# Deeper pipelines in the second norm's node stage and in the relation stage, with row values loaded as broadcasts

## The diff under test

In `n3`, TensorE's products are read one to two steps later: `v` and `h` have three banks instead of two, `vt` and `h2t` four buffers, `h2` and `first_edge` six. In `e3` the turned tile has two banks, the message sum four, `part` and `run` four buffers and `by_rel` three; reads come one to three steps later. `kind` and `keep` are now loaded to all 128 partitions by a broadcast load each, and VectorE reads them from SBUF; the two products with the row of ones and their two banks are gone. TensorE's program in both stages, VectorE's in `e3` and GpSimd's in `n3` are written out instead of looped.

```diff
+AHEAD = 6
+def kind_values_of(scratch, i):
+    return scratch["col_tab"].rearrange("s a c -> s (a c)")[bass.ds(i, 1), ROWS:2 * ROWS].rearrange(
+        "a c -> (a c)").partition_broadcast(P)
...
     with Phase(nc, "n3") as ph:
-        vt, vt_ready = ph.made("vt", [D, ROWS])
+        vt, vt_ready = ph.made("vt", [D, ROWS], 4)
-        h2, h2_ready = ph.made("h2", [P, TILES, D], 4)
-        first_edge, first_edge_ready = ph.made("first_edge", [P, TILES], 4, I32)
-        scattered = ph.dma_sems("scattered")
+        h2, h2_ready = ph.made("h2", [P, TILES, D], AHEAD)
+        first_edge, first_edge_ready = ph.made("first_edge", [P, TILES], AHEAD, I32)
+        scattered = ph.dma_sems("scattered", AHEAD)
-        h2t, h2t_ready = ph.made("h2t", [D, TILES, P])
+        h2t, h2t_ready = ph.made("h2t", [D, TILES, P], 4)
-        ps_v, ps_h, ps_o = ph.banks("v"), ph.banks("h"), ph.banks("o")
+        ps_v, ps_h = ([ph.ps(f"{n}{u}") for u in range(3)] for n in ("v", "h"))
+        ps_o = ph.banks("o")
...
     with Phase(nc, "e3") as ph:
-        kind, kind_in = ph.loaded("kind", [1, 2, ROWS], BF16)
-        keep, keep_in = ph.loaded("keep", [1, 2, ROWS], BF16)
+        kind, kind_in = ph.loaded("kind", [P, ROWS], BF16)
+        keep, keep_in = ph.loaded("keep", [P, ROWS], BF16)
-        part, part_ready = ph.made("part", [P, TILES, D])
+        part, part_ready = ph.made("part", [P, TILES, D], 4)
-        by_rel, by_rel_ready = ph.made("by_rel", [D, RELS, ROWS])
+        by_rel, by_rel_ready = ph.made("by_rel", [D, RELS, ROWS], 3)
-        run, run_ready = ph.made("run", [D, ROWS])
+        run, run_ready = ph.made("run", [D, ROWS], 4)
-        ps_t, ps_y, ps_k = ph.ps("t"), ph.ps("y"), ph.ps("k")
-        ps_m, ps_r = ph.banks("m"), ph.banks("r")
+        ps_t, ps_r = ph.banks("t"), ph.banks("r")
+        ps_m = [ph.ps(f"m{u}") for u in range(4)]
...
-                    sp.dma_start(flat(at(kind, u)), col_values_of(scratch, j)).then_inc(at(kind_in, u), 16)
-                j = i - 7
+                    sp.dma_start(at(kind, u)[:, :], kind_values_of(scratch, j)).then_inc(at(kind_in, u), 16)
+                j = i - 8
...
-                    sp.dma_start(flat(at(keep, u - 7)), col_values_of(scratch, j)).then_inc(at(keep_in, u - 7), 16)
+                    sp.dma_start(at(keep, u)[:, :], keep_values_of(scratch, j)).then_inc(at(keep_in, u), 16)
...
         @block.gpsimd
-                j = i - 11
+                j = i - 14
...
         @block.vector
-                        ins = dve.scalar_tensor_tensor(at(by_rel, u - 5)[:, r, :], flat(ps_y), float(r),
-                                                       at(part_t, u - 5)[:, :], ALU.is_equal, ALU.mult)
+                        ins = dve.scalar_tensor_tensor(at(by_rel, u - 6)[:, r, :], at(kind, u - 6)[:, :], float(r),
+                                                       at(part_t, u - 6)[:, :], ALU.is_equal, ALU.mult)
...
-                    dve.tensor_tensor_scan(at(run, u - 8)[:, :], flat(ps_k), at(msg, u - 8)[:, :], before,
+                    dve.tensor_tensor_scan(at(run, u - 10)[:, :], at(keep, u - 10)[:, :], at(msg, u - 10)[:, :], before,
                                            ALU.mult, ALU.add).then_inc(run_ready, 1)
...
-            run_steps(dve, body, S, 8, 12)
+            each_step(body, S, 10)
...
         @block.tensor
-                    pe.matmul(flat(ps_k), k.ones_row[:, :], at(keep, u - 7)[:, 0, :], start=True, stop=True
-                              ).then_inc(keep_done, 1)
...
-                    pe.matmul(flat(ps_y), k.ones_row[:, :], at(kind, u)[:, 1, :], start=True, stop=True
-                              ).then_inc(type_done, 1)
-            run_steps(pe, body, S, 9, 12)
+            each_step(body, S, 11)
```

More of the change, by code:

```diff
@@ L1992, in body @@
                     sp.dma_start(at(ut, u)[:, :], cols_of(scratch["ut"], i)).then_inc(at(ut_in, u), 16)
[L1993 to L1996, removed]
+                j = i - 2
+                if live(j, S):
+                    if begun(j - 4):
+                        sp.wait_ge(x2_ready, j - 3)
+                    sp.dma_start(flat(at(x1, j)), rows_of(scratch["x1"], j)).then_inc(at(x1_in, j), 16)
+                j = i - 10
                 if live(j, S):
                     sp.wait_ge(own_ready, j + 1)
-                    sp.dma_start(rows_of(scratch["sum"][0:size.rows, :], j), flat(at(own, u - 5))
-                                 ).then_inc(at(own_out, u - 5), 16)
-            each_step(body, S, 5)
+                    sp.dma_start(rows_of(scratch["sum"][0:size.rows, :], j), flat(at(own, j))
+                                 ).then_inc(at(own_out, j), 16)
+            each_step(body, S, 10)
             for u in range(SLOTS):
@@ L2006, in _, with body @@
         def _(pool):
[L2007 to L2017, removed]
+            def body(j, u):
+                pool.wait_ge(first_edge_ready, j + 1)
+                pool.wait_ge(h2_ready, j + 1)
+                pool.sem_inc(pool_turn, 1)
+                scatter(pool, scratch["at_first"], at(h2, j), at(first_edge, j), size.rows - 1, at(scattered, j))
+            each_step(body, S, 0)
+            for u in range(AHEAD):
+                pool.wait_ge(scattered[u], len(range(u, S, AHEAD)) * TILES * 16)
         @block.scalar
@@ L2023, in body @@
             def body(i, u):
[L2024 to L2030, removed]
+                j = i - 7
                 if live(j, S):
                     act.wait_ge(h2_turned, j + 1)
[L2033 to L2036, removed]
+                    if begun(j - 4):
+                        act.wait_ge(own_done, j - 3)
+                    act.activation(at(h2t, j)[:, :, :], at(ps_h, j)[:, :, :], ACT.Copy).then_inc(h2t_ready, 1)
+                if live(i, S):
+                    act.wait_ge(at(ut_in, i), moved(i, i))
+                    if begun(i - 4):
+                        act.wait_ge(turned_back, i - 3)
+                    act.activation(at(vt, i)[:, :], at(ut, i)[:, :], ACT.Identity, bias=k.bn2_shift[:, :],
+                                   scale=k.bn2_scale[:, :]).then_inc(vt_ready, 1)
+                j = i - 4
                 if live(j, S):
@@ L2039, in body @@
                     if not stays(j):
[L2040 to L2046, removed]
+                        act.dma_start(rows_of(scratch["x2"], j), flat(at(x2, j))).then_inc(at(x2_out, j), 16)
+                    if begun(j - AHEAD):
+                        act.wait_ge(h2_turned, j - AHEAD + 1)
+                        act.wait_ge(at(scattered, j), j // AHEAD * TILES * 16)
+                    norm.apply(act, at(h2, j), home(x2, held, j), ACT.Relu, j, j).then_inc(h2_ready, 1)
+                j = i - 3
                 if live(j, S):
-                    norm.std_of(act, k, j, u - 1)
-            each_step(body, S, 3)
+                    norm.std_of(act, k, j, j)
+            each_step(body, S, 7)
             for u in range(SLOTS):
@@ L2069, in body @@
                     for t in range(TILES):
-                        ins = pe.matmul(at(ps_o, u - 3)[:, t, :], at(h2t, u - 3)[:, t, :], k.w_center_cat[:, :],
-                                        start=True, stop=True)
+                        ins = pe.matmul(at(ps_o, j)[:, t, :], at(h2t, j)[:, t, :], k.w_center_cat[:, :], start=True,
+                                        stop=True)
                     ins.then_inc(own_done, 1)
-                j = i - 2
+                if live(i, S):
+                    pe.wait_ge(vt_ready, i + 1)
+                    if begun(i - 3):
+                        pe.wait_ge(x2_ready, i - 2)
+                    for t in range(TILES):
+                        ins = pe.transpose(at(ps_v, i)[:, t, :], at(vt, i)[:, t * P:(t + 1) * P], k.ident[:, :])
+                    ins.then_inc(turned_back, 1)
+                j = i - 4
                 if live(j, S):
                     pe.wait_ge(h2_ready, j + 1)
-                    if begun(j - 2):
-                        pe.wait_ge(h2t_ready, j - 1)
+                    if begun(j - 3):
+                        pe.wait_ge(h2t_ready, j - 2)
                     for t in range(TILES):
-                        ins = pe.transpose(at(ps_h, u)[:, t, :], at(h2, u - 2)[:, t, :], k.ident[:, :])
+                        ins = pe.transpose(at(ps_h, j)[:, t, :], at(h2, j)[:, t, :], k.ident[:, :])
                     ins.then_inc(h2_turned, 1)
-            run_steps(pe, body, S, 3)
+            each_step(body, S, 7)
         @block.vector
@@ L2087, in body @@
             def body(i, u):
-                if live(i - 2, S):
-                    norm.scale_of(dve, i - 2, u - 2, h2_ready)
-                j = i - 1
+                j = i - 4
+                if live(j, S):
+                    norm.scale_of(dve, j, j, h2_ready)
+                j = i - 9
+                if live(j, S):
+                    dve.wait_ge(own_done, j + 1)
+                    if begun(j - 4):
```

(102 more changed lines are left out.)

5 lines of the change are left out of this document (2 added, 3 removed).

## The program it belongs to

```python
def _batchnorm(h, gamma, beta): ...
h = _batchnorm(h + ff, bn2_g, bn2_b)          # end of layer 1
x = x + h
h = jnp.maximum(_layernorm(x, axis=-1), 0.0)  # input of layer 2
proj_center_node = node_attr @ W_center_node  # then @ its half of W_concat_node
...
h = jnp.maximum(_layernorm(x, axis=-1), 0.0)  # input of layer 3
for r in range(weight.shape[0]):              # 8 relations
    rel_mask = (edge_type == r).astype(x.dtype)
    transformed = x @ weight[r]
    msgs = transformed[src] * rel_mask[:, None]
    sums = jax.ops.segment_sum(msgs, dst, num_segments=N)
    counts = jax.ops.segment_sum(rel_mask, dst, num_segments=N)
    mean = jnp.where(counts[:, None] > 0, sums / jnp.maximum(counts, 1.0)[:, None], 0.0)
    out = out + mean
return out + bias
```

## The kernel as it stood

| | |
|---|---|
| median of three runs | 5542.25 us |
| profiled execution: time, span | 5555.1 us, 5553.3 us |
| mean granted TensorE clock | 0.848 |
| busy, share of the span: TensorE, VectorE, ScalarE, GpSimd | 69%, 70%, 35%, 55% |
| node stage, first and last scatter begin at | 2716.41 and, of those seen, 3220.05 us |
| node stage, 2900 to 3180 us: busy TensorE, VectorE, ScalarE, GpSimd | 162.92, 154.43, 164.99, 213.64 us (218 scatters) |
| relation stage, first gather and last scatter begin at | 4298.4 and 5349.6 us |
| relation stage, 4900 to 5300 us: busy TensorE, VectorE, ScalarE, GpSimd | 345.97, 316.38, 125.92, 303.76 us (303 transfers) |
| relation stage, wait of GpSimd ahead of its first scatter | 14.77 us |
| relation stage, last waits of GpSimd for `res` | 1.14, 3.58, 3.58, 3.14, 3.15, 2.93 us |

### Its profile

The page is one execution under the profiler, slowest core; times in us unless marked ns, Lnnn a source line. Parts: engine busy times, 40 slices in busy tenths (PEclk is TensorE's granted clock), DMA queues, the critical chain, the costliest instruction groups (busy, mean ns, idle before and its releaser), DMA issues. The chain is left out here.

```text
span 5553.3 us, 76132 instructions
## 1 busy us (share of the span) xinstructions
PE 3833.0 (69%) x16966; PEld 2539.6 (46%) x16966; DVE 3883.3 (70%) x12531; ACT 1957.7 (35%) x4351; POOL 3048.6 (55%) x2764
## 2 busy tenths in 40 slices
PE   2777643332799986699765568788565788888830
PEld 1555433332477775544455456676422343333310
DVE  4766658884588876866655556666498887878756
ACT  1555523331122222356555522222165333333310
POOL 3666627776776600000377768888600677777730
PEclk7999965555899999999877788999799899999965
DMA  8666657774566627966676667777598111111149
GB/s 290 146 140 145 143 150 233 215 213 148 176 182 181 180 57 233 309 201 210 211 227 218 213 139 130 129 130 130 106 348 305 35 33 37 40 42 44 44 157 369
DMA packets 912553, 921.52 MB, mean 166 GB/s; under 512 B 164711, under 2 KB 615031, under 8 KB 912111
## 3 DMA queue, kind: packets, MB, share of 16 engines
q1 hardware_dynamic: 528378, 525.51, 32.9%
q10 hardware_dynamic: 251957, 246.40, 13.1%
q0 software_dynamic: 131904, 146.31, 12.6%
HBM read 525.03 MB, written 426.96 MB: 171 GB/s over the span
## 5 line engine op out<-in xcount | busy, mean ns | idle before, releaser
L684 POOL DMA_INDIRECT at_first_table<-n_h,n_first_edge x784 | 807.6, 1030 | 1119.1 <-ACT n_h L292 786.5
L2582 PE MATMUL e_m<-e_by_rel,rel_w 128*128 128x512 f32 x1568 | 726.3, 618 | 0.0
L676 POOL DMA_INDIRECT e_xs<-x_table,e_idx x392 | 376.8, 961 | 421.0 <-DMA e_idx<-idx_table 301.9
L676 POOL DMA_INDIRECT e_x<-x,e_idx x392 | 406.5, 1037 | 246.6 <-DMA e_idx<-idx_table 123.2
L676 POOL DMA_INDIRECT e_hs<-h_table,e_idx x392 | 421.7, 1076 | 175.5 <-issue 109.0
L2496 DVE SCALAR_TENSOR_TENSOR e_by_rel<-e_y,e_part_t 128x512 f32<-128x512 f32 x784 | 476.2, 678 | 33.5 <-PE e_y L2597 25.6
L684 POOL DMA_INDIRECT rel_sum_table<-e_res,scat_placed x392 | 406.5, 1037 | 149.7 <-issue 117.1
L2582 PEld LDWEIGHTS e_m<-e_by_rel,rel_w 128*128 128x128 f32 x1568 | 305.2, 200 | 351.8 <-issue 351.8
L964 PE MATMUL n_m<-n_mean,n_pick 128*128 128x129 f32 x784 | 204.1, 441 | 347.7 <-DVE n_pick L1029 347.7
L268 ACT ACTIVATE e_norm_std<-e_norm_moments,eps 128x4 f32<-128x4 f32 x196 | 58.3, 297 | 981.7 <-DVE e_norm_moments L260 981.7
L292 ACT ACTIVATE n_h<-n_x,n_norm_shift,n_norm_rstd 128x128 f32<-128x128 f32 x684 | 280.7, 482 | 317.7 <-issue 245.8
(11 more groups left out here) (398 smaller groups left out, 10123.6 us busy)
## 6 DMA issues: line engine op xcount, KB each, us to landing
x_table<-n_x ACTq DMA_DIRECT2D x244, 256.0 KB
n_x<-x_table SPq DMA_DIRECT2D x244, 256.0 KB
mean_runs_table<-e_packed SPq DMA_DIRECT2D x196, 130.0 KB
n_mean<-mean_runs_table SPq DMA_DIRECT2D x392, 65.0 KB
at_first_table<-zero ACTq DMA_DIRECT2D x1, 25088.0 KB, 84.5
e_edge<-edge128T SPq DMA_DIRECT2D x98, 256.0 KB
e_keep<-col_tab_table SPq DMA_DIRECT2D x196, 128.0 KB
n_x<-x SPq DMA_DIRECT2D x98, 256.0 KB
```

Of the source, the lines that this page charges most:

```text
L676: pool.indirect_dma_start(out=tile[:, t, :], out_offset=None, in_=table, in_offset=bass.IndirectOffsetOnAxis(ap=idx[:, col + t:col + t + 1 ...
L684: pool.indirect_dma_start(out=table, out_offset=bass.IndirectOffsetOnAxis(ap=idx[:, t:t + 1], axis=0), in_=tile[:, t, :], in_offset=None, ...
L2582: ins = pe.matmul(flat(at(ps_m, u - 6)), k.rel_w[:, r, :], at(by_rel, u - 6)[:, r, :], start=(r == 0), stop=(r == RELS - 1))
```

## On the chip

New time over old: 1.0278, so slower.

The changed kernel takes 5693.80 us (median of 8 runs, 5684.46 to 5705.14) where the kernel before takes 5542.43 us beside it (8 runs, 5535.05 to 5544.43). The ratio is 1.0278, with a 95% interval of 1.0267 to 1.0290: 151 us slower by the medians. The profiled execution of the changed kernel took 5710.42 us, its span is 5708.7 us, and its mean granted TensorE clock 0.841.

The account below looks back on a forecast made before the run. The prediction took GpSimd to pace both stages and to be held by VectorE's two-SBUF-input operations: 5542 + 529 - 10, about 6060 us, range 5680 to 6100.

Parts of the forecast that it names:

- GpSimd paces both stages: Relation and node stages: GpSimd's transfers fill 10.5 us and 5.1 us a step, so TensorE savings shorten nothing that ends last.
- VectorE's operations keep their length when their source moves to SBUF: Relation stage: the eight by_rel operations (4.85 us a step together) and the scan (1.27 us) were expected unchanged in length.
- Such operations hold GpSimd up: Relation stage: GpSimd's transfer stands while VectorE has two SBUF inputs; a scatter meeting an add took 1.49 us, not 0.98.
- The other support that the prediction named: Attention stage: a transfer begun inside four back-to-back picks ended only 0.82 us after the last of them.
- GpSimd loses the whole stretch of copies and scan: Relation stage: about 6.05 us a step held, less 0.65, loses 5.4 us, over 98 steps 529 us; the likeliest case.
- a second case: Relation stage: GpSimd gets in after each single operation, losing 1.5 to 2.2 us a step, for 5690 to 5750 us.
- About 10 us come back from shorter waits at the start and the end: Relation stage: 15 us wait before the first scatter and some 17 us of short end waits may shrink; 10 us allowed.

## Looking back

### Why the prediction was right in its direction and wrong in its size

**Main cause.** The relation stage is paced by GpSimd, which prepares 784 gathers and scatters one after the other. The change made VectorE read the edge types and the run flags from SBUF, so that its eight masked copies and its scan of each step had two SBUF inputs instead of one from SBUF and one from PSUM, and while such an operation runs, GpSimd's transfer stands. Mean transfers grew from 0.96 and 1.04 us to 1.21 and 1.26 us over the stage, 181.5 us in all. With these reads alone, at the old depths, the kernel took 5680.3 us beside 5536.0 us (+144 us). With everything changed but both operands read from PSUM, it took 5558.3 us. The whole change costs 151 us.

The moved operands also went from f32 to bf16. That is not what holds GpSimd: in the kernel before, the attention stage's scan reads one input as bf16 from SBUF and the other from PSUM, and 90 gathers that ran into it all took 0.94 to 0.95 us. The first edge stage of the same kernel has such a scan with both inputs in SBUF, and there gathers took up to 1.92 us.

```profile
1493.55 1.28 DVE L1327 TENSOR_TENSOR_SCAN e_hdt<-e_keep,e_hdt,e_hd 128x512 f32<-128x512 bf16 x1
1493.67 0.95 POOL L676 DMA_INDIRECT e_hs<-h_table,e_idx  x1 [0.30 <-issue]
...
483.31 1.27 DVE L787 TENSOR_TENSOR_SCAN e_run<-e_keep,e_run,e_msg 128x512 f32<-128x512 bf16 x1
483.42 1.92 POOL L676 DMA_INDIRECT e_x<-x,e_idx  x1 [0.31 <-issue]
484.50 1.02 DVE L796 TENSOR_SCALAR e_pick<-place_row,e_row 128x128 f32<-128x128 f32 x4
```

**GpSimd paces both stages, so that time saved on TensorE is worth nothing: right.** The node stage's window holds 218 scatters in 280 us before and after. The node stage's part of the change alone gave a ratio of 1.0007 (0.9997 to 1.0016).

**VectorE's operations keep their length when their source moves to SBUF: right.** 678 and 680 ns for a masked copy, 1270 and 1276 ns for the scan.

**Such operations hold GpSimd up: right.** It was read from one scatter of the kernel before, which took 1.49 us instead of 0.98 when it met an add of two SBUF tiles. The Trainium skill says the same on its page "SBUF — State Buffer", section "Who interferes with whom": a VectorE instruction with two SBUF inputs contends with a GpSimd instruction that reads SBUF, and one with at most one SBUF input, outside the modes in which it uses two ports, does not. The trace agrees for the operations of this change: with both operands from PSUM no transfer lost more than 0.06 us to a masked copy or the scan, and with two SBUF inputs 249 did. The other support that the prediction named is of another kind: the four picks of the attention stage (comparisons that build a matrix of ones and zeros) read one SBUF tile and one value per partition, not two tiles.

**GpSimd loses the whole stretch of copies and scan, 5.4 us a step and 529 us in all: wrong, and this is the step that failed.** It took one transfer of the attention stage, held through four picks in a row, for the rule. The trace after shows that GpSimd mostly gets in after the operation in flight: 171 transfers that met a masked copy were held to about its end and lost 83.7 us, 0.49 us each, and 57 that met the scan lost 26.6 us. Only 21 were held over several copies, all to the end of the eighth, and lost 76.1 us. Together that is 186.4 us, 1.9 us a step.

The prediction had a second case, in which GpSimd gets in after each single operation, at 1.5 to 2.2 us a step and 5690 to 5750 us (its low end leaves out the 10 us that it counts back elsewhere). The measured 5693.8 us lie in it, but in part by luck: the single holds it describes came to 110.3 us, 1.1 us a step, and only the 21 long holds, which it did not have, fill the rest.

The kernel before would have warned of the step that failed. Of the 32 gathers that ran into the attention stage's picks, 17 were held past the last pick and 15 took 0.94 to 1.08 us. And the scan of the first edge stage, in the lines above, is the very operation with two SBUF inputs: the gather begun 0.11 us after its start ended 0.76 us after the scan's end, at 485.34, while the four picks that follow the scan without a gap ran until 485.52. It was held by one operation, and went on while the next ones ran.

**About 10 us come back from shorter waits at the start and the end: wrong.** GpSimd's waits for finished sums did fall, from 32.3 to 15.9 us, but not by the later reads: the wait ahead of the first scatter stayed (14.8 us before, 15.3 after), and those at the end went. With the SBUF reads alone, at the old depths, the waits were down to 23.0 us as well, which fits a GpSimd that has itself become slower. With both operands from PSUM and the later reads kept, these waits were 44.7 us, and the kernel was 22 us slower than before (ratio 1.0037, 1.0023 to 1.0052). Of these 22 us the trace of that run shows 7.6 us in the relation stage (1059.8 us for 1052.2) and 2 us in the node stage. It may be 15 us in the relation stage, as the unchanged stage took only 1045.2 us in another execution. Where the others lie was not settled: the larger loads, the longer programs and the deeper pipeline were not run one by one.

### What to carry to other kernels

Look first at which engine paces the stage. If it is GpSimd with gathers and scatters, and VectorE's other operand lies in SBUF, an operand that VectorE reads from PSUM is worth keeping there, even at the price of a product with a row of ones. The two products took 0.76 us a step of TensorE's time, which did not set the pace here, while their removal, with the operands in SBUF, cost 1.5 us a step on GpSimd (144 us over 98 steps). When a row of the trace shows a hold, look for more rows of the same kind, and for those of operations with the same sources, before taking how long it lasts as a rule.

### What the runs showed of the hardware

- A held scatter ends 0.86 us after the end of the masked copy that held it (4753.91 and 4754.77 us in the changed kernel). Undisturbed it takes 0.98 us, so by an estimate from these two figures it stops some 0.12 us after its start and goes on when it is let in. A gather held by the scan ends 0.75 us after the scan's end (4910.01 and 4910.76 us).
- The engines fall into step. After a hold the next transfer asks 1.8 us later, three copies on, and again in the middle of one. So most held transfers take one of a few lengths: of the 228 that were held for one operation, 142 took 1.47 to 1.51 us at a masked copy and 50 took 1.40 to 1.41 us at the scan.
- Most long holds begin at one spot. Of 32 transfers (30 of them scatters) that began 1.07 to 1.10 us after the first of the eight copies, 18 took 4.63 to 4.66 us, held to the end of the eighth, and the others 1.02 to 1.06 us. Counted 0.12 us after their start, they came just after the third copy had begun (1.18 us after the first) and before the second had ended (1.26 us). With the SBUF reads alone, 12 of 14 long holds began 1.06 to 1.12 us after the first copy. Three long holds of the changed kernel began elsewhere (0.05, 1.19 and 2.77 us after the first copy). And the overlap of two copies is not enough: 36 transfers came as near to the start of the second copy, up to 0.05 us after it, and none took over 1.06 us. What lets the long hold happen stays open. The section "SBUF: two separate sides" of the Trainium skill's page "SBUF — State Buffer" says that whoever starts first has the shared ports for the whole instruction and the other fully blocks. The short holds agree with that; the long ones of 4.64 us outlast six further instructions, so one instruction is not the bound.
- Picks of 255 columns, which read one SBUF tile and one value per partition, hold gathers too: 17 of 32 gathers that ran into four of them in a row took 1.54 to 2.06 us and ended 0.82 to 0.83 us after the last pick.
- A wait of VectorE between its own masked copies made the eight last 5.74 us instead of 4.87 us, and took 86 us off the kernel.
